# A twelve-block transformer kernel on Trainium2: the same steps in an order from a re-fitted planner

## Chip, cores and metric

One core of one Trainium2 chip. The metric is device time in microseconds (us) of one execution; the times of the kernel before are 1463.11, 1463.79 and 1463.74, median 1463.74.

## What is computed

Sixteen sequences of 128 tokens by 128 features pass through four layers of three blocks each (self-attention, cross-attention to a context of 128 x 96, feed-forward), all in fp32. Each block normalises x, scales and shifts it by values made from a condition vector of the sequence, computes, and adds the result to x:

```python
x = _L0(x, cond, ctx)   # 16 heads of 64, rotary positions on q and k; gelu feed-forward 128 -> 512 -> 128
x = _L1(x, cond, ctx)   # 16 heads of 8; gelu (tanh form)
x = _L2(x, cond, ctx)   # 16 heads of 64; a * gelu(gate)
x = _L3(x, cond, ctx)   # 16 heads of 8, normalised per head in self-attention; silu(a) * b; gated sums

attn = softmax(einsum('bhid,bhjd->bhij', q, k) * scale)
x = x + einsum('bhij,bhjd->bhid', attn, v).reshape(...) @ wo + bo
```

Sequences don't touch each other.

## The kernel before, in words

The blocks are numbered b = 0 to 11 and of four kinds: rope (0, 1), small (3, 4, 9, 10), flat (6, 7) and ff (2, 5, 8, 11). Six sets of SBUF buffers (STREAMS = 6) hold six sequences at a time; sequence s takes the set of s - 6. PSUM is eight banks of 512 columns, handed from step to step.

`steps_of(b, s)` lists the steps of a block of one sequence: for each its engine, a cost in us, the steps it waits for, the PSUM banks it fills and the one it empties. The steps of an attention block are: VectorE statistics (stats, aggr), GpSimd power of -1/2 (L1102) and bias row (xb, L1134), VectorE norm (L1282), TensorE transpose T (L765) and its modulated copy out of PSUM (ScalarE L1027 or VectorE L1340), TensorE products Q, K (L801), V (L817), scores S (L902 rope, L915 flat, L888 small), then for each of four groups of four heads: VectorE maximum (L1322), ScalarE exp with its sum (L1015), VectorE reciprocal (L1331), GpSimd or VectorE scaling prob (L1163, L1412), four TensorE transposes PT (L925) and the copy back (VectorE L1487 or ScalarE L1053); at the end TensorE's values O (L952) or MX (L939), the output product PJ (L966) and VectorE's sum (L1231, L1241). In rope blocks VectorE turns q and k with a sum on GpSimd (L1156). A feed-forward has U (L827), gelu or tanh on ScalarE, and D (L977).

S steps of rope and small blocks use the TensorE array in strips of 32 rows, those of flat blocks in strips of 64 rows, O in strips of 64 columns, MX in strips of 32 columns; all else uses it whole (`tiling_of`). A product of 128 columns in fp32 is two matmul records in the trace.

`schedule()` runs in Python when the program is written. It is a list scheduler: it keeps a modelled time at which each engine is free, and again and again, for each engine, picks the ready step with the smallest start minus LEAN times rank; of the engines' picks the earliest start is placed. The rank is the modelled length of the longest chain behind the step, less AGE per sequence number, plus FAVOUR for the kind of step and TURN for the sequence. KEEP says how many banks must stay open beside those that a step fills; AHEAD how far a scores step may run ahead of ScalarE. For some steps two engines may be taken (`takers`), and the scheduler's pick decides. Out come ORDER, one fixed list of steps per engine, and the banks. Each engine's block of the program walks its list, waiting on the semaphores that count the other engines' finished steps (`fresh` leaves out a wait that an earlier one covers). SP issues the loads of a later sequence and the stores in the order of the sums in VectorE's list. What the planner's times say is never used on the chip: only the order is.

The planner of before adds, to the start of a step, its cost, a tail by engine (`tail_of`) and the time SIGHT until a waiting engine sees it.

Of the kernel before, what the change touches and what calls it, by code (L numbers as in the profile page):

```python
# [33 lines left out]
for _n, _w in [("ident", 128), ("neghalf", 1), ("cos", 128), ("sin", 128), ("negsin", 128), ("center", 128),  # L34
# [31 lines left out]
FAVOUR = {  # L66
    (POOL, "RK", "rope"): -14, (POOL, "inverse", "small"): 44, (POOL, "power", "ff"): 26,
    (POOL, "prob", "rope"): -46, (POOL, "xb", "ff"): -96, (POOL, "xb", "small"): 8, (ACTE, "O", "flat"): 62,
    (ACTE, "O", "rope"): -2, (ACTE, "U0", "ff"): -28, (ACTE, "V", "rope"): 2, (ACTE, "exp", "flat"): -28,
    (ACTE, "exp", "rope"): -176, (ACTE, "exp", "small"): -28, (PE, "G", "small"): 48, (PE, "K", "rope"): -18,  # L70
    (PE, "MX", "small"): -16, (PE, "O", "flat"): -2, (PE, "O", "rope"): -24, (PE, "PJ", "rope"): -6,
    (PE, "PT", "flat"): -2, (PE, "PT", "rope"): 10, (PE, "Q", "small"): 2, (PE, "S", "flat"): -4,
    (PE, "S", "rope"): 12, (PE, "S", "small"): 90, (PE, "T", "flat"): -66, (PE, "T", "rope"): -4,
    (PE, "T", "small"): 2, (PE, "V", "flat"): 2, (PE, "V", "rope"): -40, (PE, "V", "small"): -30,
    (PE, "VAR", "small"): 46, (DVE, "CT", "rope"): 174, (DVE, "FOLD", "small"): 78, (DVE, "HC", "small"): 166,
    (DVE, "K", "flat"): -68, (DVE, "K", "rope"): -22, (DVE, "K", "small"): -124, (DVE, "PT", "flat"): 10,
    (DVE, "PT", "rope"): 52, (DVE, "Q", "flat"): 200, (DVE, "T", "ff"): 98, (DVE, "T", "flat"): -4,
    (DVE, "T", "small"): 42, (DVE, "U1", "ff"): 68, (DVE, "V", "small"): 4, (DVE, "VAR", "small"): 22,
    (DVE, "aggr", "flat"): 32, (DVE, "aggr", "rope"): -154, (DVE, "factors", "small"): -32,
    (DVE, "heads", "small"): -26, (DVE, "max", "small"): -34, (DVE, "norm", "ff"): 6, (DVE, "norm", "rope"): -12,  # L80
    (DVE, "rcp", "rope"): -14, (DVE, "rcp", "small"): 100, (DVE, "squares", "small"): 114,
    (DVE, "stats", "rope"): -200, (DVE, "sum", "ff"): -28, (DVE, "sum", "flat"): 96, (DVE, "sum", "small"): 8}
# [3 lines left out]
    (PE, "D", "ff"): 1, (PE, "FOLD", "small"): 3, (PE, "G", "small"): 4, (PE, "HC", "small"): 1,  # L86
    (PE, "K", "flat"): 2, (PE, "K", "rope"): 2, (PE, "KV", "small"): 1, (PE, "MODA", "rope"): 3,
    (PE, "MODB", "rope"): 1, (PE, "MX", "small"): 1, (PE, "O", "flat"): 2, (PE, "O", "rope"): 1,
# [9 lines left out]
def steps_of(b, s):  # L98
# [9 lines left out]
    if (b, s) == (0, 0):  # L108
        for part, products, sums in (("MODA", 0.45, 1.3), ("MODB", 4.4, 3.6)):
            add(PE, part, products, fills=(part,))  # L110
            add(DVE, part, sums, (PE, part), empties=part)
# [9 lines left out]
    elif OUT_ROW[b] is not None:  # L121
        add(POOL, "xb", 0.41, *before)
# [222 lines left out]


def schedule():

# [1276 lines left out]
```

## Time and profile before

| what | value |
|---|---|
| median of three runs | 1463.74 us |
| profiled execution, span | 1463.5 us |
| instructions | 40756 |
| TensorE, matmul records busy | 1392.6 us (95%) |
| TensorE, weight loads busy | 1162.2 us (79%) |
| VectorE busy | 1317.9 us (90%) |
| ScalarE busy | 1136.5 us (78%) |
| GpSimd busy | 867.6 us (59%) |
| mean granted clock of TensorE | 0.992 |

The profile has for each instruction a record with start and length. PE is TensorE's matmuls, PEld its weight loads, DVE VectorE, ACT ScalarE, POOL GpSimd, SP the engine that issues most DMAs. A record can be longer than the time until the next one starts, since the engines are pipelined. "Idle before" is the gap ahead of an instruction, with what ended it behind the arrow; "x8" behind a row is the number of instructions that it merges.

### The profile page before, as it was taken

The page shows a single profiled execution, that of the slowest core. Times are in us where ns is not written, and L with a number is a line of the kernel's source. Part 1 is how long each engine was busy: PE and PEld are TensorE (multiplying, and loading weights), DVE is VectorE, ACT ScalarE, POOL GpSimd, SP SyncE. Part 2 cuts the span into 40 slices and gives each one's busy share as a digit, 9 for nine tenths or more (in the row PEclk, how much of TensorE's full clock was granted, in tenths as well). Part 3 has the DMA queues.
Part 4 walks back from the last instruction along what each step waited for, and adds up shares of the span by engine and source line. Part 5 has one row for each costly group of instructions (what it writes and reads, how often), then busy time and mean ns, then how long its engine had stood idle before and what let it go on. Part 6 is the DMA issues. An engine that isn't in the chain of part 4 may idle for free.

```text
span 1463.5 us, 40756 instructions
## 1 busy us (share of the span) xinstructions
PE 1392.6 (95%) x15146; PEld 1162.2 (79%) x15146; DVE 1317.9 (90%) x3619; ACT 1136.5 (78%) x4910; POOL 867.6 (59%) x985
## 2 busy tenths in 40 slices
PE   6999899999999999999999999999999999999987
PEld 6888688887878788778887887788877888888855
DVE  7988989989999998898899999999999898899797
ACT  2667879767787888797788858658789888879685
POOL 5655744646676674663556577776675453556463
PEclk9999999999999999999999999999999999999989
DMA  9300000000000000000000000000000000000000
GB/s 292 131 2 2 2 2 7 2 13 8 13 7 4 9 2 2 1 8 2 7 7 8 18 9 8 12 4 9 2 2 2 2 2 7 12 2 7 13 7 6
DMA packets 17558, 23.83 MB, mean 16 GB/s; under 512 B 4672, under 2 KB 13904, under 8 KB 17360
## 3 DMA queue, kind: packets, MB, share of 16 engines
q1 hardware_dynamic: 15664, 17.49, 4.0%
q10 hardware_dynamic: 1696, 3.72, 0.7%
q8 instruction: 121, 1.98, 0.6%
q14 instruction: 77, 0.63, 0.1%
HBM read 20.13 MB, written 1.07 MB: 14 GB/s over the span
## 4 chain that ended last, share of the span: by engine, by line
PE 60%; DVE 24%; ACT 10%; POOL 3%; issue 1%; ACTq 0%; DMA 0%; SPq 0%; DVEq 0%
PE ps L801 11%; PE ps L925 10%; ACT E L1015 7%; DVE negmax L1322 6%; PE ps L952 6%; PE ps L817 5%; PE ps L966 5%; PE ps L827 5%; PE ps L888 4%; PE ps L902 3%; DVE E L1487 3%; PE ps L977 3%; PE ps L939 2%; POOL E L1163 2%; PE ps L915 2%; DVE E L1390 2%
## 5 line engine op out<-in xcount | busy, mean ns | idle before, releaser
L1015 ACT ACTIVATE E<-ps,negmax 128x128 f32<-128x128 f32 x2048 | 730.4, 430 | 55.4 <-DVE negmax L1322 51.2
L1163 POOL TENSOR_TENSOR E<-E,rinv 128x512 f32<-128x512 f32 x456 | 482.4, 1067 | 259.1 <-DVE rinv L1331 257.4
L1015 ACT ACTIVATION_READ_ACCUMULATOR E<-ps,negmax 128x1 f32 x2048 | 541.9, 270 | 0.0
L1322 DVE TENSOR_REDUCE negmax<-ps 128x4 f32<-128x512 f32 x512 | 331.4, 681 | 26.7 <-PE ps L888 12.7
L925 PE MATMUL ps<-consts,E 128*128 128x128 f32 x2048 | 294.7, 279 | 17.4 <-POOL E L1163 7.0
L925 PEld LDWEIGHTS ps<-consts,E 128*128 128x128 f32 x2048 | 231.0, 143 | 87.7 <-POOL E L1163 36.6
L1053 ACT ACTIVATE E<-ps 128x512 f32<-128x512 f32 x243 | 149.5, 633 | 105.0 <-PE ps L925 104.3
L1487 DVE COPY E<-ps 128x512 f32<-128x512 f32 x269 | 180.6, 682 | 10.7 <-PE ps L925 9.1
L1156 POOL TENSOR_TENSOR E<-E,prod 128x512 f32<-128x512 f32 x117 | 148.6, 1277 | 49.5 <-DVE prod L1393 36.3
L1102 POOL TENSOR_TENSOR rstd<-ve,consts 128x1 f32<-128x1 f32 (+1 forms) x192 | 110.2, 576 | 110.5 <-DVE ve L1275 103.2
L952 PE MATMUL ps<-E,VV 128*64 128x128 f32 x2048 | 132.2, 277 | 2.7 <-ACT E L1015 1.4
L952 PEld LDWEIGHTS ps<-E,VV 128*64 128x64 f32 x2048 | 109.9, 137 | 20.5 <-issue 6.0
L1134 POOL TENSOR_TENSOR xb<-X,rows 128x128 f32<-128x128 f32 x124 | 56.7, 458 | 112.8 <-DVE X L1231 107.0
L827 PE MATMUL ps<-hT,w_f 128*128 128x128 f32 x768 | 100.7, 279 | 2.5 <-ACT hT L1027 1.7
L827 PEld LDWEIGHTS ps<-hT,w_f 128*128 128x128 f32 x768 | 91.8, 192 | 9.5 <-ACT hT L1027 3.7
L1027 ACT ACTIVATE hT<-ps,mod 128x128 f32<-128x128 f32 x99 | 45.5, 470 | 67.5 <-PE ps L765 67.0
L1331 DVE RECIPROCAL rinv<-sums 128x4 f32<-128x4 f32 x512 | 83.7, 170 | 8.9 <-ACT E L1015 7.4
L1390 DVE TENSOR_TENSOR E<-ps,consts 128x512 f32<-128x512 f32 x128 | 87.1, 681 | 2.0 <-PE ps L801 1.5
L888 PE MATMUL ps<-E 32*128 32x512 f32 x512 | 74.6, 652 | 5.1 <-DVE E L1460 2.0
L939 PE MATMUL ps<-E,VV 128*32 128x128 f32 x2048 | 75.5, 279 | 3.7 <-DVE E L1487 2.5
L977 PE MATMUL ps<-w_f,E 128*128 128x128 f32 x512 | 68.7, 279 | 2.7 <-DVE E L1526 2.7
L1282 DVE TENSOR_SCALAR xn<-X,mv,rstd 128x128 f32<-128x128 f32 x176 | 65.4, 376 | 6.4 <-POOL rstd L1102 6.1
(154 smaller groups left out, 2745.4 us busy)
## 6 DMA issues: line engine op xcount, KB each, us to landing
VV<-all_gates SPq DMA_DIRECT2D x16, 192.0 KB, 3.0
w_f<-res_f SPq DMA_DIRECT2D x6, 256.0 KB, 10.5
w_cq<-res_cq SPq DMA_DIRECT2D x2, 512.0 KB, 9.8
w_co<-res_co SPq DMA_DIRECT2D x2, 512.0 KB, 12.9
w_f<-res_f SPq DMA_DIRECT2D x2, 512.0 KB, 8.4
out_x<-X SPq DMA_DIRECT2D x16, 64.0 KB, 1.5
E<-in_x SPq DMA_DIRECT2D x15, 64.0 KB, 1.8
w_ck<-res_ck SPq DMA_DIRECT2D x2, 384.0 KB, 11.1
```

Source lines behind the costliest of these rows:

```text
L801: last = mm(bank(u, j * N, (j + 1) * N), wt[:, t * 128:(t + 1) * 128], src, start=True, stop=True)
L827: last = mm(bank(u, j * N, (j + 1) * N), wt[:, t * 128:(t + 1) * 128], hT[p][:, :], start=True, stop=True)
L888: last = mm(bank(unit), small_q[p][q0:q0 + 32, :], small_k[p][q0:q0 + 32, :, :], start=True, stop=True)
L925: last = nc.tensor.transpose(bank(u, j * N, (j + 1) * N), E[p][:, T4 * g + j, :], c("ident"))
L952: last = mm(ps[p0:p0 + DH, u[0], j * N:(j + 1) * N], VV[p][:, t * 128 + p0:t * 128 + p0 + DH], E[p][:, T4 * g + j, :], start=True, stop=Tr ...
L1015: last = nc.scalar.activation(E[p][:, h, :], bank(u, j * N, (j + 1) * N), ACT.Exp, bias=negmax[p][:, h:h + 1], accum_out=sums[p][:, h:h + 1])
L1053: nc.scalar.activation(E[p][:, T4 * g:T4 * g + T4, :], bank(u).rearrange("p (t n) -> p t n", t=T4), ACT.Copy).then_inc(done[ACTE], 1)
L1156: tt(rot, rot, prod[:, m % 2, :], ALU.add).then_inc(done[POOL], 1)
L1163: tt(e, e, rinv[p][:, T4 * g:T4 * g + T4].unsqueeze(2).broadcast_to([N, T4, N]), ALU.mult).then_inc(done[POOL], 1)
L1322: nc.vector.tensor_reduce(negmax[p][:, T4 * g:T4 * g + T4], bank(u).rearrange("p (h m) -> p h m", h=T4), AX, ALU.max, negate=True).then_in ...
L1390: tt(E[p][:, T4 * g:T4 * g + T4, :], bank(u).rearrange("p (t n) -> p t n", t=T4), c("cos").unsqueeze(1).broadcast_to([128, T4, N]), ALU.mult)
L1487: nc.vector.tensor_copy(flat(E[p][:, T4 * g:T4 * g + T4, :]), bank(u)).then_inc(done[DVE], 1)
```

## The change

Only the planner changes; what each step does is as it was. The constants of waiting and of tiling changes, the durations, the form of the priorities and the loop that places steps are other. FAVOUR and KEEP go by block number instead of kind; NUDGE adds to the rank of a sequence's block, per class of engine (TensorE, VectorE and GpSimd, ScalarE), anew in each stretch of 300 placed steps (24 stretches).

```diff
-SIGHT = {PE: 0.06, DVE: 0.04, ACTE: 0.04, POOL: 0.085}
-OWN_RESULT = 0.03
-REACH = {PE: 0.22, DVE: 0.12, ACTE: 0.17, POOL: 0.12}
-TABLE_LOAD = 1.45
+WAIT = {PE: 0.323, DVE: 0.128, ACTE: 0.142, POOL: 0.118}
+SECOND_WAIT = 0.062
+TABLE_LOAD = 1.283
 PORT_SWITCH = 0.04
-FIRST_STEP = 5.0
-WINDOW, PHASE, IDLE_BELOW, BUSY_FROM, HALVED = 3.413, 1.0, 0.4, 0.8, 1.95
-ENTER_TILED = {"row32": 0.094, "row64": 0.094, "col32": 0.12, "col64": 0.1}
-LEAVE_TILED = {"row32": 0.1, "row64": 0.1, "col32": 0.114, "col64": 0.151}
-AGE = 14.8
-TURN = [0, 0, 0, -9, -4, 2, 5, -3, 7, 1, -13, -3, 0, -8, 13, 24]
-AHEAD = {"flat": 2.4, "rope": 4.0}
-LEAN = {PE: 0.00173, DVE: 0.0, ACTE: 0.0, POOL: 0.0}
+WINDOW, PHASE, IDLE_BELOW, BUSY_FROM, HALVED = 3.413, 0.9, 0.4, 0.8, 1.95
+ENTER = {"col64": 0.131, "col32": 0.137, "row64": 0.179, "row32": 0.179, "whole": 0.166, "turned": 0.12}
+LEAVE = {"whole": 0.03, "row32": 0.0, "col32": 0.0, "col64": 0.02, "row64": 0.02}
+AGE = 15.465501949025398
+TURN = [28.51320733855761, 6.258415519971328, -9.461246619389597, ...
+AHEAD = {"flat": 11.306008264835151, "rope": 33.05555600487674}
+LEAN = {PE: 0.0026508594628530248, DVE: 0.00019118938131162518, ACTE: 0.00031220983686491556, POOL: 0.00010025918061590955}
...
-    (PE, "S", "rope"): 12, (PE, "S", "small"): 90, (PE, "T", "flat"): -66, (PE, "T", "rope"): -4,
+    (PE, "S"): {0: 10.67732649753611, 1: 7.928157573419999, 10: 91.76177652784082, 3: 117.34681041529592, 4: 159.94039682265787, 6: 64.05805106415693, 7: -3.1238799473189833, 9: 106.9877745970074},
...
-    (PE, "S", "flat"): 2, (PE, "S", "small"): 2, (PE, "T", "flat"): 1, (PE, "T", "small"): 2, (PE, "U1", "ff"): 2,
+    (PE, "S"): {0: 2, 10: 2, 3: 2, 4: 3, 6: 2, 7: 1, 9: 3}, (PE, "T"): {0: 1, 1: 1, 10: 2, 11: 1, 4: 3, 5: 1, 7: 1},
...
+STRETCH = 300
+CLASS = {PE: 0, DVE: 1, POOL: 1, ACTE: 2}
+NUDGE = {
+    0: {
+      (0, 0): (0, 31, -109), (0, 1): (-34, 163, -16), (0, 2): (88, 16, 0), (0, 3): (27, 0, 78), (0, 4): (0, -1, 0),
...
-            add(PE, "S0", 1.9, *[(POOL, "R" + n) for n in ("Q0", "K0", "Q1", "K1")], fills=("S0", "S1", "S2", "S3"))
+            add(PE, "S0", 1.817, *[(POOL, "R" + n) for n in ("Q0", "K0", "Q1", "K1")], fills=("S0", "S1", "S2", "S3"))
...
-            add(PE, f"S{2 * i}", 0.98, (DVE, f"Q{i}"), (DVE, f"K{i}"), fills=(f"S{2 * i}", f"S{2 * i + 1}"))
+            add(PE, f"S{2 * i}", 0.893, (DVE, f"Q{i}"), (DVE, f"K{i}"), fills=(f"S{2 * i}", f"S{2 * i + 1}"))
...
-        add(ACTE, f"exp{g}", 1.372, (DVE, f"max{g}"), empties=f"S{g}")
+        add(ACTE, f"exp{g}", 1.398, (DVE, f"max{g}"), empties=f"S{g}")
...
-    return {DVE: 0.32, ACTE: 0.25} if step in ("T", "CT") else {DVE: 0.24, ACTE: 0.25} if step == "PV" else {}
+    return {DVE: 0.298, ACTE: 0.35} if step in ("T", "CT") else {DVE: 0.24, ACTE: 0.259} if step == "PV" else {}
...
+def wait_of(key, engine):
+    step = key[1]
     if engine == PE:
-        if step == "PJ":
-            return 0.23
-        return 0.21 if step[0] == "O" else 0.18 if step in ("K", "Q", "RS", "PJ0", "PJ1") else 0.17
-    if engine == ACTE:
-        return 0.175 if step[:3] == "exp" or step[0] == "O" or step[:2] == "PT" else 0.14
-    return 0.08 if engine == DVE else 0.04
+        return 0.277 if is_transpose(key) else 0.337 if step[0] == "S" else 0.294 if step[:2] == "MX" \
+            else 0.288 if step[0] == "O" else WAIT[PE]
+    return 0.148 if engine == DVE and step in ("T", "CT") else WAIT[engine]
...
-        return {"MODA": 4.5, "K0": 8.0, "K1": 8.0, "Q0": 9.5, "Q1": 9.5, "V0": 11.0, "V1": 11.0, "MODB": 22.0}.get(step, 0.0)
+        return {"MODA": 6.3, "K0": 15.0, "K1": 15.0, "Q0": 16.5, "Q1": 16.5, "V0": 18.0, "V1": 18.0, "MODB": 29.0}.get(step, 0.0)
...
+        if len(end) % STRETCH == 0:
+            nudges = NUDGE.get(len(end) // STRETCH, {})
+            rank = {key: stable[key] + nudges.get(key[2:], (0, 0, 0))[CLASS[key[0]]] for key in cost}
...
-                score = (start + 0.0 - LEAN[e] * rank[key], -rank[key], index[key])
+                score = (start + dislike - LEAN[e] * rank[key], -rank[key], index[key])
```

In the new loop a step that waits for another engine starts WAIT after that engine's end (`wait_of`), for a bank likewise, and on TensorE SECOND_WAIT later when two waits are new; `switch` adds LEAVE of the old and ENTER of the new tiling; `dislike` is 0 throughout.

## Rows read from the trace of the kernel before

**Rows 1.** The page: span and busy time, share, count by engine.
```profile
span 1463.5 us, 40756 instructions
...
PE 1392.6 (95%) x15146; PEld 1162.2 (79%) x15146; DVE 1317.9 (90%) x3619; ACT 1136.5 (78%) x4910; POOL 867.6 (59%) x985
```

**Rows 2.** Busy us by stretch: PE, PEld, DVE, ACT, POOL; clock, DMA share, GB/s.
```profile
0.00:14.20 14.20, 1.48 (x5) 1.11 (x5) 4.81 (x29) 1.96 (x3) 2.49 (x8) 1.00 0.81 247
14.20:60.00 45.80, 45.59 (x491) 41.46 (x491) 42.51 (x133) 23.20 (x108) 31.49 (x32) 0.93 0.79 260
60.00:1400.00 1340.00, 1295.11 (x14189) 1083.71 (x14187) 1219.22 (x3325) 1069.88 (x4603) 805.99 (x915) 1.00 0.02 6
400.00:500.00 100.00, 95.60 (x1080) 78.34 (x1082) 96.92 (x263) 79.26 (x338) 68.28 (x71) 1.00 0.03 6
1200.00:1300.00 100.00, 99.12 (x1008) 85.03 (x1008) 86.86 (x239) 81.98 (x325) 49.17 (x61) 1.00 0.02 8
1400.00:1440.00 40.00, 33.88 (x297) 22.50 (x296) 35.64 (x96) 31.19 (x157) 22.86 (x26) 0.83 0.01 3
1440.00:1464.00 24.00, 16.54 (x167) 13.40 (x167) 15.72 (x41) 10.29 (x43) 4.72 (x6) 0.95 0.03 10
```

**Rows 3.** Groups of TensorE matmul records: busy us, mean ns, idle before.
```profile
L925 PE MATMUL ps<-consts,E 128*128 128x128 f32 x2048 | 294.7, 279 | 17.4 <-POOL E L1163 7.0 <-ACT E L1015 2.4 <-DVE rinv L1331 1.8
L952 PE MATMUL ps<-E,VV 128*64 128x128 f32 x2048 | 132.2, 277 | 2.7 <-ACT E L1015 1.4 <-DVE E L1487 1.1
...
L888 PE MATMUL ps<-E 32*128 32x512 f32 x512 | 74.6, 652 | 5.1 <-DVE E L1460 2.0 <-DVE VV L1444 0.8 <-DVE hT L1340 0.7
...
L915 PE MATMUL ps<-E 64*128 64x128 f32 x1024 | 66.8, 279 | 0.4 <-DVE X L1231 0.2
L902 PE MATMUL ps<-E 32*128 32x128 f32 x2048 | 66.0, 276 | 3.1 <-DVE E L1487 0.8 <-ACT E L1015 0.7 <-DVE rinv L1331 0.6
L817 PE MATMUL ps<-w_wv,hT 128*128 128x512 f32 x128 | 63.6, 599 | 0.0
```

**Rows 4.** Timeline around a wait of TensorE: start us, length us, instructions merged.
```profile
704.14 0.81 ACT L1027 ACTIVATE hT<-ps,mod 128x128 f32<-128x128 f32 x2 [2.59 <-PE ps L765]
...
704.65 0.97 PEld L827 LDWEIGHTS ps<-hT,w_f 128*128 128x128 f32 x8 [0.68 <-ACT hT L1027]
704.65 1.16 PE L827 MATMUL ps<-hT,w_f 128*128 128x128 f32 x8 [0.44 <-ACT hT L1027]
...
705.65 1.06 PE L801 MATMUL ps<-hT,w_cq 128*128 128x128 f32 x8
...
706.54 1.06 PE L801 MATMUL ps<-ctxT,w_ck 96*128 96x128 f32 x8
```

**Rows 5.** Timeline of TensorE's matmuls across changes of tiling.
```profile
38.43 1.02 PE L817 MATMUL ps<-w_wv,hT 128*128 128x512 f32 x2
39.38 2.07 PE L902 MATMUL ps<-E 32*128 32x128 f32 x64
41.38 0.65 PE L925 MATMUL ps<-consts,E 128*128 128x128 f32 x4
41.96 1.09 PE L952 MATMUL ps<-E,VV 128*64 128x128 f32 x16
42.99 0.66 PE L925 MATMUL ps<-consts,E 128*128 128x128 f32 x4
43.48 1.02 PE L817 MATMUL ps<-w_wv,hT 128*128 128x512 f32 x2
44.34 0.83 PE L966 MATMUL ps<-w_wo,E 128*128 128x128 f32 x6
```

**Rows 6.** Waits, whole kernel: who <- for whom: us, times, longest us.
```profile
PEld ps L925 <- POOL E L1163: 36.6, 73, 1.5
```

**Rows 7.** The chain that ended last, one of ScalarE's pieces: start us, us.
```profile
574.32 5.71 ACT E L1015 x32
```

**Rows 8.** The page: DMA issues of the input loads: KB each, us to landing.
```profile
E<-in_x SPq DMA_DIRECT2D x15, 64.0 KB, 1.8
```

More of the change, by code:

```diff
@@ L313, in kind_of @@
     engine, step, b, _ = key
-    return engine, step if step in ("U0", "U1") else step.rstrip("0123"), KIND[b]
+    return engine, step if step in ("U0", "U1") else step.rstrip("0123"), b
 class Clock:
@@ L328, in is_halved, with run @@
         return self.halved[w]
-    def run(self, t, work):
+    def run(self, t, work, counts):
         while work > 1e-12:
@@ L336, in run @@
             if can >= work:
-                self.busy[w] += work / speed
+                self.busy[w] += work / speed * counts
                 t += work / speed
@@ L340, in run @@
             else:
-                self.busy[w] += until - t
+                self.busy[w] += (until - t) * counts
                 work -= can
@@ L344, in run, with problem @@
         return t
-def schedule():
+def problem():
     cost, after, fills, empties, users, way = {}, {}, {}, {}, {}, {}
@@ L399, in make_ready, with begin @@
         for e in cost_on[key]:
-            known[key, e] = max([end[a] + (SIGHT[e] if placed[a] != e else OWN_RESULT if e != PE else -1e9)
-                                 for a in after[key]] + [arrival(key)])
+            known[key, e] = max([end[a] for a in after[key] if not (e == PE and placed[a] == PE)] + [-9.0]) + wait_of(key, e)
             ready[e].append(key)
+    def begin(key, e, banks):
+        t = known[key, e]
+        waits = {}
+        for a in after[key]:
+            if placed[a] != e:
+                waits[placed[a]] = max(waits.get(placed[a], 0), done[a])
+        for i in banks:
+            if emptied[i] is not None:
+                t = max(t, vacant[i] + wait_of(key, e))
+                a = emptied[i]
+                waits[placed[a]] = max(waits.get(placed[a], 0), done[a])
+        if turning[key] and len(turned) >= 2:
+            t = max(t, end[turned[-2]] + wait_of(key, e))
+        able = free[e]
+        if e == PE:
+            able += switch(array, tiling[key], key)
+            if t > able and sum(waits[f] > covered[e, f] for f in waits) > 1:
+                t += SECOND_WAIT
+        elif e == ACTE and table_for[key] not in (None, table):
+            able += TABLE_LOAD
+        start = max(able, t, arrival(key))
+        if port[key] and e == DVE and pool_from <= start - 0.06 < pool_to:
+            start = pool_to + PORT_SWITCH
+        return start, waits
     for key in cost:
@@ L441, in schedule @@
         placed[key] = e
-        free[e] = clock.run(start, cost[key]) if e == PE else start + cost_on[key][e]
-        end[key] = free[e] + tail_of(key, e)
+        for f in waits:
+            covered[e, f] = max(covered[e, f], waits[f])
+        free[e] = clock.run(start, cost[key], 0.13 if key[1] == "MODB" else 1.0) if e == PE else start + cost_on[key][e]
+        end[key] = free[e]
         order[e].append(key)
+        done[key] = len(order[e])
         array = tiling[key] if e == PE else array
```

245 lines of the change are left out of this document (143 added, 102 removed), and 120 rows, old and new, of the table NUDGE.

## Prediction

> **What bounds the kernel now.** I read the page's busy shares first [rows 1], then the busy times by stretch [rows 2], then the groups of TensorE lines [rows 3], then the timeline of single TensorE steps [rows 4, 5], then who waited [rows 6], and the pace of ScalarE's exps and of the input loads [rows 7, 8]. The page gives TensorE as 95% busy and VectorE as 90% [rows 1], which looks as if 71 us of TensorE were free. It is more. In a stretch where steps follow with no wait, a step of 8 matmul records of 128 columns starts 0.89 us after the one before it, so a record costs 0.111 us [rows 4]; its own record is 0.28 us long, because a record also spans its time in the pipeline [rows 3]. So I count work by records times spacing. Of 15146 records, 2048 (L952) and 1024 (L915) run two abreast in the array, 2048 (L939, as many as L902's, whose row stands for both), 2048 (L902) and 512 four times wider ones (L888) four abreast, and 256 (L817, in three groups of 128, 64 and 64, of which one stands) have 512 columns [rows 3] and cost 0.43 us each (a V step of two takes 0.86) [rows 5]. In records of 128 columns one abreast that is: L925 2048, L952 1024, L915 512, L939 512, L902 512, L888 512, the other lines 5162; 10282 x 0.111 = 1141 us, and 256 x 0.43 = 110, in all 1251 us of pure streaming.
>
> Between steps that use the array whole and those that use it in strips the array must be changed. A V step takes 0.86 us ahead of a whole step and 0.95 ahead of a strip step (+0.09); a rope S step (64 records four abreast, 16 x 0.111 = 1.78) takes 2.00 until the next one starts, an O step (8 x 0.111 = 0.89) takes 1.03 (+0.22 and +0.14) [rows 5]. The order that the scheduler of before writes has 550 such changes, half in and half out (275 x 0.09 + 275 x 0.16) = 69 us. The start costs 12.7 us (14.2 less 1.5 busy) [rows 2]. Against the span, 1463.5 - 1251 - 69 - 13 = **130 us of waits on TensorE**, nearly twice what its idle shows. One reason is in [rows 4]: after a wait the weight load and the matmul begin together at 704.65, and the next step starts 1.00 us later, not 0.89. Each wait costs 0.11 us more than its gap, since the load that normally lies under the matmul before is bare.
>
> In the steady part, 60 to 1400, nobody else is at its limit for long: VectorE is busy for 91% of it, and for 97% of its fullest 100 us, ScalarE for 80%, GpSimd for 60% [rows 2]. The waits are many small ones, above all of the transposes of the probabilities (L925) on GpSimd's scaling (L1163), 36.6 us in 73 waits [rows 6].
>
> **The change part by part.** No instruction is added but semaphore waits where the order differs, and the choice of engine for the steps that two engines may take. What moves is the order on four engines, the banks, and through VectorE's order the DMA issues of SP. Terms against the profiled execution (1463.5 us; the median of the runs, 1463.74, is 0.2 above it):
>
> Start: the loads decide it (DMA share 0.81 until 14.2 us, then TensorE has work without a break to 60: 45.59 busy of 45.80 [rows 2]). The new table of arrivals moves the planner's origin to that of the trace (K0 from 8.0 to 15.0). Value 0, bounds -2 to +2.
>
> Durations and waits of the planner. From ScalarE's start of the first of two Ts (704.14) to the TensorE step behind it is 0.51 us and to the step after that 1.51 [rows 4]. The old planner lays 0.25 + 0.14 + 0.06 + 0.893 = 1.34 there, the new one 0.35 + 0.323 + 0.893 = 1.57. So the old plan ran 0.17 short at every such handover and its order is tight where the chip is late; the new one is 0.06 long. It can't be priced by itself: it is the reason to believe that the new order keeps what it plans. An exp step (four heads; 16 heads in a row take 5.71 us, 1.43 for four [rows 7]) is planned at 1.398 instead of 1.372.
>
> The steady part. The yardstick is weight-load busy time, a fixed amount of work whatever the order. From 60 to 1400, all at full clock, it is 1083.7 us in 1340, a rate of 0.809 [rows 2]. The best 100 us (1200 to 1300) run at 0.850. If all ran so, 1083.7 / 0.850 = 1275, 65 us less: the lower bound. The upper bound of this term is a loss, sized with the rival on scores below. That stretch has a light mix, VectorE only 87%, so I don't take all of it; a search with a priority per block and per sequence in each 300 steps has what it takes to fill local holes, so I take half, **-33 us**.
>
> The end. From 1400 on weight loads are 22.50 + 13.40 = 35.9 us of 64, rate 0.56; in 1400 to 1440 TensorE's granted clock was 0.83, after it had been idle in pieces: loss by waits and by the lower level together [rows 2]. Here only small attention blocks and feed-forwards of the last sequences are left, each a chain over three engines. At 0.85 the 35.9 us would take 42, 22 less; but the last 14 us or so are one sequence's chain, which no order shortens. New start offsets per sequence (TURN) let them end more staggered. Half: **-10 us**; bounds 0 and -22.
>
> Tiling changes: how many the new order has is not known. The new planner charges 0.209 + 0.166 for a way in and out of row strips, the rows say 0.09 + 0.22 with 0.04 of it in the step [rows 5]; it avoids them somewhat more than they are worth. 20 fewer pairs would give 20 x 0.25 = 5 us, counted inside the steady term. Moved DMAs: SP waits for VectorE's sums in VectorE's own order, so a wait there can't overtake; an input load queued behind an earlier sum needs 1.8 us to land [rows 8], while the sequence that holds the buffers still has its last block to do when the load is issued. Value 0; bound above, 1.8 us for each of the 10 sequences that follow another, 18 us, if every one came that late and nothing else were ready.
>
> Sum: 1463.5 + 0 - 33 - 10 = 1420 us.
>
> On TensorE's headroom the rows give 5% by matmul records and 21% by weight loads [rows 1]. The Trainium skill, Perfetto Trace Analysis, section Identifying the Most-Contended Engine, says that matmul busy time is not a good measure of the distance to the roofline and that the weight loads' busy share is. By the matmul share the lowest time would be 1393 us, by the other well under 1300; the trace here agrees that the first hides waits, by [rows 4].
>
> **Rivals.** *The holes fill nearly everywhere.* Steady -65 and end -22 give 1377 at the extreme; at a rate of 0.84 (1083.7 / 0.84 = 1290, -50) and -17 at the end it is 1396 us. For it: the old planner was wrong by a known sort of error. Against it: VectorE's 1317.9 us of records leave little slack at 1377 (96%).
>
> *VectorE binds.* In 400 to 500 it is at 97% while weight loads run at 0.78 [rows 2]; there no order of TensorE helps, and only what moves from VectorE to ScalarE does. The new table also makes ScalarE's T dearer (0.35 for 0.25), which pushes steps onto VectorE. If half of the steady part is of this kind, the steady term is -10 and the end -5: 1448 us.
>
> *Scores too early, slower.* A score step (S) fills four of the eight PSUM banks (two in flat blocks), and they come free only after ScalarE's exps, 1.43 us a bank [rows 7]. The limit by which a score step may run ahead of ScalarE goes from 2.4 to 11.3 us (flat) and from 4.0 to 33.1 (rope), which is nearly none. TensorE then finds no bank for the transposes and projections that feed the others. There are 160 such steps; each that comes too early costs TensorE one bank's exps, 1.43 us. The forecast gain of 43 us is gone at 30 of them, and at 42 of them (one in four) the time is 1420 + 60 = 1480 us. Against it: the planner counts banks exactly and KEEP asks for more of them to stay open ahead of some scores (blocks 4 and 9: 3 instead of 2; block 0: 2 instead of none).
>
> *The clock falls in more places.* From 60 to 1400 it stood at full; it fell only at the start and after 1400, where TensorE had holes [rows 2]. A stretch like 1400 to 1440 loses 0.17 x 40 = 7 us. Should the new order bunch transposes with holes between, seven such stretches would undo the gain: 1420 + 48 = 1468 us. The Trainium skill, TensorE: Matmul & The Clock Gate, Part 4, holds that transposes do not count as busy the same way for the clock; the trace shows full clock over 2048 of them, mixed with other work.
>
> *The order hardly differs in effect.* Same holes in other places: 1463 us.
>
> **How the numbers follow.** A measurement of this kernel tells 0.2% (2.9 us) from no change. Forecast (1400 to 1440): 0.50. Nearly all holes: 0.10. VectorE binds (1440 to 1461): 0.20. No effect: 0.07. Scores too early: 0.10. Clock: 0.03. So faster 0.80, same 0.07, slower 0.13. The range goes from 1392, which leaves out half of the second case (0.05), to 1464, which leaves out the slower ones and part of the no-effect case (0.15).
>
> **What would show it.** Right: TensorE weight loads above 82% of the span, the rate from 60 to 1400 at 0.825 to 0.84, L925's waits on L1163 (36.6 us, 73 times) clearly down, the last 64 us at a rate of 0.65 or better, full clock until some 60 us before the end. VectorE binding: its share at 93% or more with TensorE's waits moved to VectorE's copies. Scores too early: TensorE waiting for ScalarE (L1015), now hardly in the list. Wrong altogether: a rate at or below 0.809 in the steady part.

## The result and the profile after

The median went from 1463.76 to **1451.7 us** (four runs each, 1451.31 to 1452.01), a ratio of 0.9917 with a 95% interval of 0.9903 to 0.9931: faster by 12 us, or 0.8%. The forecast was 1420 in 1392 to 1464. The direction was right and the time lies in the range; the gain is under a third of the 43 us forecast. The profiled execution spans 1449.7 us.

The page after, span and busy times by engine, against [rows 1]:

```profile
span 1449.7 us, 40683 instructions
PE 1384.8 (96%) x15146; PEld 1160.9 (80%) x15146; DVE 1295.8 (89%) x3571; ACT 1129.2 (78%) x4913; POOL 905.0 (62%) x1021
```

VectorE has 48 instructions fewer and GpSimd 36 more: the planner gave GpSimd 485 of the scalings prob (L1344 now) where the old one gave it 456. Busy times by stretch after, columns as in [rows 2]:

```profile
0.00:14.20 14.20, 2.05 (x8) 1.70 (x8) 5.10 (x34) 1.96 (x3) 2.87 (x9) 1.00 0.81 257
14.20:60.00 45.80, 44.52 (x444) 37.97 (x445) 41.33 (x127) 20.36 (x82) 31.65 (x31) 0.93 0.76 258
60.00:1400.00 1340.00, 1300.59 (x14340) 1093.02 (x14338) 1210.04 (x3309) 1076.97 (x4687) 849.71 (x960) 1.00 0.02 6
400.00:500.00 100.00, 95.35 (x1063) 76.47 (x1063) 96.36 (x275) 85.09 (x387) 71.94 (x78) 1.00 0.03 9
1200.00:1300.00 100.00, 99.42 (x1009) 85.63 (x1009) 89.24 (x239) 76.84 (x350) 56.70 (x67) 1.00 0.02 6
1400.00:1440.00 40.00, 31.70 (x316) 22.95 (x313) 34.65 (x93) 28.37 (x141) 20.24 (x22) 0.91 0.01 3
1440.00:1464.00 24.00, 5.94 (x48) 5.30 (x46) 4.68 (x13) 1.53 (x3) 0.55 (x1) 0.99 0.03 8
```

Read by the yardstick of the prediction, weight-load busy time, with 0.81 as its usual rate:

| stretch | loads before | loads after | worth |
|---|---|---|---|
| 0 to 60 | 42.57 | 39.67 | 2.90 / 0.81 = 3.6 us lost |
| 60 to 1400 | 1083.71, rate 0.809 | 1093.02, rate 0.816 | 9.31 / 0.81 = 11.5 us won |
| 1400 to the end | 35.90 in 63.5 us | 28.25 in 49.7 us | 19.2 us over 35.90 / 0.81 before, 14.8 after: 4.4 us won |
| all | 1162.2 | 1160.9 | 1.2 / 0.81 = 1.5 us less load time |

Together 13.8 us, as between the spans. The stretch of best rate hardly moved (0.856 for 0.850), and the worst one, 400 to 500, got worse (0.765 for 0.783). Who made TensorE wait, after (engine, line, who was waited for: us, times, longest), against [rows 6]:

```profile
PEld ps L1106 <- POOL E L1344: 36.9, 77, 1.6
...
PEld ps L946 <- DVE xn L1463: 21.3, 36, 1.6
...
PEld ps L946 <- DVE cn L1465: 10.9, 5, 7.4
```

L1106 is L925 of before, L1344 is L1163: the wait that should have gone down stayed. L946 is the transpose T (L765), L1463 the norm of VectorE (L1282). That pair changed. First the norm of before, then that of after (its line's instructions: shortest, median and longest in ns, and who waited for it):

```profile
L1282 DVE TENSOR_SCALAR xn<-X,mv,rstd x176: 313/339/1284, 53.7 to 1454.4; 128x128 f32<-128x128 f32 x176
...
who waited for it (us, times):
  PEld ps L765: 11.7, 27
```

```profile
L1463 DVE TENSOR_SCALAR xn<-X,mv,rstd x176: 309/340/1356, 66.0 to 1441.1; 128x128 f32<-128x128 f32 x176
...
who waited for it (us, times):
  PEld ps L946: 21.3, 36
```

The same instruction on data of the same shape, usually 0.34 us, lasts up to 1.36 us, and TensorE's wait for it has nearly doubled. Counting the records of both norms (x and context) that are over 0.12 us longer than the median of their line gives 21 with 11.0 us in excess before, and 46 with 22.5 us after; over all of VectorE's lines it is 32 us before and 43 after. Each of the 39 long ones among the norms of x (L1463) ends 0.078 to 0.088 us after the end of a GpSimd step. The timeline of one of them after (start, length, engine, line, in brackets the idle time before):

```profile
1147.11 1.03 DVE L1593 TENSOR_TENSOR E<-E,rinv 128x512 f32<-128x512 f32 x1
...
1147.55 0.99 POOL L1283 TENSOR_TENSOR rstd<-ve,consts 128x1 f32<-128x1 f32 x1
...
1148.56 1.04 POOL L1344 TENSOR_TENSOR E<-E,rinv 128x512 f32<-128x512 f32 x1
1148.58 1.10 DVE L1463 TENSOR_SCALAR xn<-X,mv,rstd 128x128 f32<-128x128 f32 x1
...
1149.73 0.14 PEld L946 LDWEIGHTS ps<-consts,xn 128*128 128x128 f32 x1 [1.25 <-DVE xn L1463]
1149.73 0.33 PE L946 MATMUL ps<-consts,xn 128*128 128x128 f32 x1 [1.01 <-DVE xn L1463]
```

GpSimd ends the power step on which this norm waits at 1148.54 and goes on with a scaling at 1148.56. The norm starts at 1148.58 and ends at 1149.68, 0.08 after GpSimd's step instead of 0.34 after its own start. It was held by GpSimd, and TensorE went 1.25 us without a weight load and 1.01 without a matmul.

It goes the other way round too: the power step took 0.99 us for its usual 0.55, as VectorE's scaling with two SBUF inputs (L1593) was running when it began. Counted as above, GpSimd's records are 16 us over their medians before and 16 after, so this side doesn't tell the two orders apart.

The Trainium skill, SBUF — State Buffer, section SBUF: two separate sides, says that VectorE and GpSimd share one port pair as an exclusive lock: the one that starts first keeps it for its whole instruction, if VectorE's is in a two-port mode, or has two SBUF inputs while GpSimd's reads SBUF. The trace agrees for the hold itself, by these rows. That the norm then needs only 0.08 us more, and not its 0.34, is what the trace adds; and in 9 of the 39 the record of GpSimd's step begins after the norm's, by up to 0.14 us, so the starts of the records don't tell which came first at the port.

**What the planner knew of it.** The planner has a rule for just this. The new form is:

```python
        if port[key] and e == DVE and pool_from <= start - 0.06 < pool_to:
            start = pool_to + PORT_SWITCH
...
        if e == POOL:
            pool_from, pool_to = start, free[e]
```

It knows one GpSimd step, the last one placed, and it sees no hold by a step that began less than 0.06 us before VectorE's. The old form has the first of these gaps and not the second: it compares `start` itself. The planner's own end for its order (MODELLED) is 1408.7 us for the kernel after, 41 us under the trace; in it 24 steps are held, for 3.7 us in all.

By the planner's own times, of the 39 norms that are held on the chip 19 (9.2 of their 17.6 us) start while an older GpSimd step is running and a newer one has been placed. 8 (5.7 us) start within 0.06 us behind the start of the last one. 4 start up to 0.11 us ahead of GpSimd's next step. The case above is of this kind: the plan lays the norm 0.07 us before the scaling, and on the chip the scaling came 0.02 us before the norm. 3 are counted by the rule and 5 meet no GpSimd step in the plan. So a norm that lands in a row of GpSimd steps is mostly planned as free.

That is the theory, **the port theory**: the new order is full of places that the plan takes for free and where the chip holds VectorE, so it gives back there a part of what it had won. The old planner's end for its own order is 1409.9 us, 54 under the trace, or some 47 when its arrivals, 7 us earlier, are laid on the new ones. So the whole distance between plan and chip is no larger for the new order, and what the theory has to show is that the holds cost it more. The rivals: the plan's timing is short everywhere (tails, waits), so that every order loses the same; VectorE as such binds, so that any of its work is worth as much as the holds; the nudges are worth nothing on the chip.

### The profile page after: what moved, and what is told of

Read it like the earlier page. It is cut to its first block, busy times and chain, and to the rows that moved or that the text cites. A ratio compares the mean times of both kernels' runs of the same rounds, so it can differ in the third digit from the quotient of the medians.

```text
span 1449.7 us, 40683 instructions
## 1 busy us (share of the span) xinstructions
PE 1384.8 (96%) x15146; PEld 1160.9 (80%) x15146; DVE 1295.8 (89%) x3571; ACT 1129.2 (78%) x4913; POOL 905.0 (62%) x1021
## 4 chain that ended last, share of the span: by engine, by line
PE 61%; DVE 25%; ACT 9%; POOL 3%; issue 1%; ACTq 0%; DMA 0%; SPq 0%; DVEq 0%
PE ps L1106 11%; PE ps L982 10%; PE ps L1147 6%; DVE negmax L1503 6%; PE ps L1133 6%; ACT E L1196 6%; PE ps L998 4%; PE ps L1008 4%; PE ps L1069 3%; PE ps L1096 3%; PE ps L1120 3%; PE ps L1083 3%; DVE E L1668 2%; PE ps L1158 2%; DVE E L1571 2%; DVE xn L1463 2%
## 5 line engine op out<-in xcount | busy, mean ns | idle before, releaser
L1196 ACT ACTIVATE E<-ps,negmax 128x128 f32<-128x128 f32 x2048 | 725.4, 417 | 68.5 <-DVE negmax L1503 67.4
L1344 POOL TENSOR_TENSOR E<-E,rinv 128x512 f32<-128x512 f32 x485 | 505.8, 1053 | 256.3 <-DVE rinv L1512 254.6
L1196 ACT ACTIVATION_READ_ACCUMULATOR E<-ps,negmax 128x1 f32 x2048 | 521.6, 257 | 0.0
L1106 PE MATMUL ps<-consts,E 128*128 128x128 f32 x2048 | 290.8, 279 | 11.4 <-POOL E L1344 5.8
L1106 PEld LDWEIGHTS ps<-consts,E 128*128 128x128 f32 x2048 | 230.2, 142 | 73.3 <-POOL E L1344 36.9
L1234 ACT ACTIVATE E<-ps 128x512 f32<-128x512 f32 x243 | 143.2, 618 | 81.8 <-PE ps L1106 80.7
L1337 POOL TENSOR_TENSOR E<-E,prod 128x512 f32<-128x512 f32 x124 | 158.5, 1285 | 58.2 <-DVE prod L1574 41.0
L1283 POOL TENSOR_TENSOR rstd<-ve,consts 128x1 f32<-128x1 f32 (+1 forms) x192 | 114.1, 596 | 65.1 <-DVE ve L1456 50.3
L1512 DVE RECIPROCAL rinv<-sums 128x4 f32<-128x4 f32 x512 | 81.8, 167 | 11.6 <-ACT E L1196 10.5
L1463 DVE TENSOR_SCALAR xn<-X,mv,rstd 128x128 f32<-128x128 f32 x176 | 73.8, 424 | 9.9 <-POOL rstd L1283 9.5
L946 PE MATMUL ps<-consts,xn 128*128 128x128 f32 x192 | 54.6, 298 | 19.1 <-DVE cn L1465 10.0
```

The lines of the kernel that those rows point to most:

```text
L1106: last = nc.tensor.transpose(bank(u, j * N, (j + 1) * N), E[p][:, T4 * g + j, :], c("ident"))
L1196: last = nc.scalar.activation(E[p][:, h, :], bank(u, j * N, (j + 1) * N), ACT.Exp, bias=negmax[p][:, h:h + 1], accum_out=sums[p][:, h:h + 1])
L1234: nc.scalar.activation(E[p][:, T4 * g:T4 * g + T4, :], bank(u).rearrange("p (t n) -> p t n", t=T4), ACT.Copy).then_inc(done[ACTE], 1)
L1337: tt(rot, rot, prod[:, m % 2, :], ALU.add).then_inc(done[POOL], 1)
L1344: tt(e, e, rinv[p][:, T4 * g:T4 * g + T4].unsqueeze(2).broadcast_to([N, T4, N]), ALU.mult).then_inc(done[POOL], 1)
```

## The experiments

**e1, no nudges.** Is what the plan gains kept on the chip at all?

```diff
-            nudges = NUDGE.get(len(end) // STRETCH, {})
+            nudges = {}
```

> The changed kernel, but its planner adds no nudge per sequence and stretch; all other constants and priorities as changed. The planner's own end time of this order is 1440.6 us (1408.7 with the nudges). Theory P (the planner forgets that GpSimd holds VectorE's port whenever GpSimd's next step follows at once, so every order of it is short by 40 to 50 us): 1480 to 1500 us, best guess 1492, with some 130 VectorE steps held. Rival V (the nudges only fit the plan and are worth nothing on the chip): 1452 us, as the changed kernel.

Measured 1483.13 us, ratio 1.0134 (1.0119 to 1.0149). The planner's end is 1440.6, 32 us over that of the kernel after, and the profiled spans differ by 32 too (1482.0 and 1449.7). The nudges are worth on the chip what they are worth in the plan, and both plans are 41 us short. That refutes the last rival; a plan that is short everywhere would give the same. Of VectorE's records some 70 are over 0.12 us longer than usual, where 130 held steps were expected. Without the nudges the new planner is worse than the old one, by 19 us.

**e2, a planner that remembers.** e1 with a port rule that looks at GpSimd's last four steps:

```diff
-        if port[key] and e == DVE and pool_from <= start - 0.06 < pool_to:
-            start = pool_to + PORT_SWITCH
+        if port[key] and e == DVE:
+            for began, ended in pools[-4:]:
+                if began <= start - 0.06 < ended:
+                    start = ended + (0.061 if ended - start < 0.12 else PORT_SWITCH)
```

> As e1, but the planner remembers the last four GpSimd steps when it asks whether VectorE's port is held. Its own end time is then 1502.2 us. Theory P: the chip agrees with the plan for the first time, 1502 us within 6. Rival T (the 41 us between plan and chip of the changed kernel come from TensorE's waits and tiling changes, and the port has no part in it): 1502 + 41 = 1543 us.

Measured 1519.67 us, ratio 1.0384 (1.0368 to 1.0399). Neither theory's figure: the plan says 1502.2, the profiled span is 1517.9, and the gap between plan and chip falls from 41 to 16 us. That fits a port rule worth some 25 of the 41, but it is read from two orders that differ, and the edit closes the gap of 0.06 us together with the memory. A planner told more of the truth finds a much worse order, though, as its priorities were tuned to the other rule. Telling it is no remedy by itself.

**e3 and e4, the norm without the second port.** In the kernels after and before, both norms are written as a maximum over an axis of one element, which copies. Left out: the subtraction and the scaling.

```diff
-last = ts(xn[p][:, :], src, mv[p][:, 0, 0:1], rstd[p][:, 0:1], ALU.subtract, ALU.mult)
+last = nc.vector.tensor_reduce(xn[p][:, :], src.rearrange("p (f o) -> p f o", o=1), AX, ALU.max)
```

> The changed kernel's order, with VectorE's norm made as a maximum over an axis of one element, which copies x and leaves out the subtraction and the scaling; the waits are the same. Such a step reads one tensor through one port, so a running GpSimd step should not hold it. It is some 0.07 us longer by itself. Theory P: norm records of 0.4 us at most instead of up to 1.36, and 1437 us (12 to 15 less than the changed kernel). Rival T: no record gets shorter, the longer step costs 2 to 8 us, 1454 to 1460 us.

> The same edit in the kernel before, with its order. Theory P: its order loses less to the port at the norm (14 norms held by over 0.12 us against 37 after), so it gains less: 1457 to 1460 us, and the gap to e3 is 20 to 23 us instead of 12. Rival T: 1466 to 1472 us, gap 12.

Measured: after 1429.84 us (0.9767, 0.9751 to 0.9784), before 1456.69 (0.9952, 0.9938 to 0.9967). The edit is worth 22 us in the new order and 7 in the old, and the gap between the two orders grows from 12 to 27 us. The gain in the new order is larger than forecast (12 to 15 us), and so is the gap (20 to 23). No norm is long any more, and TensorE's wait for it is halved. The norm of e3:

```profile
L1463 DVE TENSOR_REDUCE xn<-X x176: 249/276/289, 64.2 to 1421.0; 128x128 f32<-128x128 f32 x176
...
who waited for it (us, times):
  PEld ps L946: 10.7, 23
```

But the record is also 0.06 us shorter than a free norm (276 ns for 340), 192 times, so this alone doesn't settle it.

**e5 and e5b, the same data with a plain copy.** The control: same copy, but an instruction that GpSimd can hold. Left out as in e3.

```diff
-last = ts(xn[p][:, :], src, mv[p][:, 0, 0:1], rstd[p][:, 0:1], ALU.subtract, ALU.mult)
+last = nc.vector.tensor_copy(xn[p][:, :], src)
```

> The kernel after, with both norms written as a plain copy of the same 128x128 (and 128x96) data (left out: subtraction and scaling, as in e3). Control for e3, where the one-port form was also 0.064 us shorter a record. Port theory: a copy between two SBUF tensors is still held by GpSimd, so norm records of over 0.9 us stay (some 30 of 192) and the time stays at 1440 to 1453 us. Length theory (e3 gained because its records were shorter, or because the copy is free of the arithmetic): within 5 us of e3's 1430 us.

> The same edit in the kernel before (left out: subtraction and scaling). Port theory: 1455 to 1464 us, holds at some 14 norms stay, so the gap between before and after stays at 9 to 15 us. Length theory: e4's 1457 us and a gap of 27 us.

Measured: after 1440.42 us (0.9843, 0.9827 to 0.9859), before 1456.23 (0.9952, 0.9937 to 0.9967). The norm of e5:

```profile
L1463 DVE COPY xn<-X x176: 191/218/1289, 64.9 to 1430.9; 128x128 f32<-128x128 f32 x176
...
who waited for it (us, times):
  PEld ps L946: 15.1, 30
```

The copy is held as the norm was (up to 1.29 us), and it is shorter than e3's one-port form when nobody holds it, 218 ns against 276. If length were what counts, e5 would beat e3. It is slower, by (0.9843 - 0.9767) x 1463 = 11 us, with some 3 us of uncertainty. In the old order the two forms have the same ratio, 0.9952. So the holds at the norms are worth **about 11 us in the new order and 0 within 3 in the old one**, and both figures are low, as e3's form is the longer one, by 11 us of records in all. The copies of e5 and e5b are 23 us shorter than the norms and win 11 and 7 us; at that rate the 11 us of records hide another 5 us in the new order and 3 in the old, an estimate. That the rest of e3's and e4's gain, 11 and 7 us, is the shorter record is what remains, not what a run shows by itself. What GpSimd loses doesn't enter: its records are 17 us over their medians in e5 and 18 in e3. The gap between the orders is 16 us here, just over the 9 to 15 expected and far from the length theory's 27; of copies of x over 0.9 us there are 12, not some 30. (e5's records of that norm that are over 0.12 us longer than their median are 39, with 18.1 us in excess, as in the kernel after, 39 with 17.6.)

**e6 and e7, as much work taken off VectorE in the same chain, without a port.** The statistics of x are taken over 16 of its 128 features (the other 112 are left out of mean and variance). It stands two steps ahead of the norm, and its record goes from 285 to 170 ns, 22 us of records in all (the page's busy time of VectorE falls by 15 us in e6 and by 17 in e7).

```diff
-nc.vector.bn_stats(st[p][:, 0, :], X[p][:, :]).then_inc(done[DVE], 1)
+nc.vector.bn_stats(st[p][:, 0, :], X[p][:, 0:16]).then_inc(done[DVE], 1)
```

> The kernel after, with the statistics of x taken over 16 of its 128 features (left out: the other 112 features in mean and variance). It shortens 192 steps of VectorE that stand in the same chain as the norm (statistics, power, norm, transpose) by about 0.11 us each, 22 us of VectorE in all, and touches no port. e3 took 34 us off VectorE's records in that chain and gained 22 us. VectorE theory (any work of VectorE ahead of T is worth the same in the new order): 22/34 of e3's gain, 14 us, so 1438 us. Port theory: only what the shorter records give, at e4's rate (7 us for 22 us), so 1443 to 1448 us.

> The same edit in the kernel before. VectorE theory: 5 to 7 us off (1457 to 1459), so that the gap to after grows from 12 to about 19 us. Port theory: 5 to 8 us off, and the gap stays at 12 us within 4.

Measured: after 1448.27 us (0.9898, 0.9883 to 0.9913), before 1458.16 (0.9967, 0.9954 to 0.9980). The shorter statistics win 2.8 us in the new order and 4.9 in the old: just past the slow end of the port theory's range and far from VectorE's 14. The gap is 10 us, 12 within the noise, and doesn't grow. So not any work of VectorE counts: the same amount taken off the norms themselves wins 11 us (e5). What binds is when the norms end.

**e8, priorities found again with the port in the sum.** The planner of after with other values of its priorities only. They come from a hill-climb that minimises the end of a replay: the steps are taken in their fixed order with the planner's durations and waits, but a VectorE step that needs the port ends no earlier than whichever GpSimd step runs when it starts, and GpSimd waits for VectorE likewise. Its constants are fitted to the traces of before, after and e1 to e4. What such a replay gives is an estimate; for after it was 6 us short of the profiled span.

```diff
-AGE = 15.465501949025398
+AGE = 15.26526
-AHEAD = {"flat": 11.306008264835151, "rope": 33.05555600487674}
+AHEAD = {"flat": 4.8215, "rope": 44.596}
...
```

> The kernel after with its planner unchanged but its priorities (FAVOUR, KEEP, TURN, AGE, LEAN, AHEAD, NUDGE) found again: the search that set them minimised not the planner's own end but that of a replay of the resulting order with a rule for the port fitted to the traces (a step of VectorE that needs the port and starts, or would still be running, while a step of GpSimd runs ends with it). The planner's own end is the same as for the kernel after, 1408.8 us against 1408.7; the replay gives 1427.5 us against 1444.2 for after (chip 1449.7). Port theory: what separates plan and chip is the port, so the new order keeps most of the 17 us: 1428 to 1438 us. Rival (the planner's own figure tells what an order is worth, and the 41 us that the chip is over it are a constant of all orders): 1447 to 1453 us.

Measured 1441.71 us, ratio 0.9856 (0.9839 to 0.9872): 21.5 us under before and 9 under after, although the planner's own figure is the same as for after. It is more than the rival allows and less than the port theory asked. The trace doesn't show it as a gain at the holds: the x norms' excess is 16.2 us against 17.6, over all lines 40 against 43, and TensorE's wait for the norm is 20.3 us in 36 waits against 21.3 in 36. A part can be the clock. Within the span TensorE's lower clock stood for 17 us in the profiled execution of after and for 3.4 in this one, which is worth at most some 7 us; and the kernel after by itself took 1448.6 to 1449.4 us where the mean granted clock was 0.996 or more and 1454.6 to 1454.9 where it was 0.991 or less (e11). The stretch from 1400 to the end at 1439.3 runs at full clock (columns as in [rows 2]):

```profile
1400.00:1440.00 40.00, 29.52 (x314) 23.00 (x314) 31.27 (x87) 22.05 (x99) 15.30 (x19) 1.00 0.03 8
```

**e9, e8 with the one-port norm of e3** (left out as there).

> The order of e8 with both norms as one-port maxima over an axis of 1, as in e3 (left out: subtraction and scaling). Port theory: the search has already kept part of the norms clear of GpSimd, so the edit gains less than the 22 us that it gained in e3: 8 to 16 us. Rival (the edit's gain is the shorter record, whatever the order): 20 us or more again.

Measured 1425.41 us (0.9740, 0.9725 to 0.9754), 16.3 us under e8, where e3 was 22 under after. At the edge of what the port theory allows and under the rival's 20, but the difference to e3's gain, 5 us, is hardly beyond the noise: the search had priced in some of the holds at most.

**e10, an order judged by the replay alone**, with the kernel after run again beside it as e11.

```diff
-ORDER, BANK_OF, FILLS, PLACED, MODELLED = schedule()
+ORDER, BANK_OF, FILLS, PLACED, MODELLED = written_out()
```

> The kernel after with its planner taken out: order, engines and banks are written out as a list. The list comes from the planner with priorities found again (as in e8, with the port in the sum, now averaged over several replays with durations and the port's constants varied), and then from some hundred thousand trial moves of single steps, kept where the replay got shorter. The replay gives 1401.4 us for it, against 1427.5 for e8's order and 1444.2 for after (chip: 1439.3 and 1449.7); without any port it gives 1401.2, so next to nothing is lost by holds on the path. Port theory (what separates plan and chip is the port, and an order that is judged with it keeps what it is given): the replay was 6 us short for after and 12 for e8, so 1407 to 1420 us. Rival (the orders exploit the replay as they exploited the plan): e8 kept 9 of 17 us, and a half again gives 1428; up to 1440 us if nothing more is kept.

> The kernel after, unchanged, on the same chip as e10, so that the two can be compared directly. All theories: 1451 to 1453 us, a ratio of 0.990 to 0.993 to the kernel before.

Measured: e10 1421.89 us (0.9719, 0.9707 to 0.9732), after 1450.99 (0.9926, 0.9912 to 0.9940). 29 us under after and 41 under before, with the same steps; two thirds of what the replay promised, 2 us beyond the slow end of the port theory's range and better than the rival's half, 1428. How much of it is fewer holds and how much the longer search is not separated. The excess over all VectorE lines is 27 us (after: 43), at the norms 12.2 (22.5).

**e12 and e13, the control.** e8 and e10 changed two things at once: the port came into the sum, and there was more searching. Here the same number of moves starts from the order of after, once without the port in the replay and once with it (edit as in e10, other lists).

> The order of the kernel after, changed by trial moves of single steps (some hundred thousand, kept where a replay of the order got shorter), with the port left out of the replay. The replay without the port goes from 1409.2 to 1407.9 us; the same order replayed with the port gives 1473.8, against 1444.2 for after, since the moves ran it into more holds (replay: 38 us at the norms against 18). Port theory: slower than after by 20 to 35 us, 1470 to 1487 us, with the norms' excess at 30 us or more. Rival (what e10 won came from the moves as such, and the port is not what separates plan and chip): as after or a little better, 1440 to 1453 us.

> The pair to e12: the same start, the same moves and as many of them, with the port in the replay, which goes from 1444.2 to 1434.5 us. Port theory: about 10 us under after, less what a search wins on paper only (e8 kept half): 1438 to 1448 us. Rival: as e12 within 5 us.

Measured: e12 1471.53 us (1.0063, 1.0047 to 1.0080), e13 1456.22 (0.9950, 0.9935 to 0.9965). An order that a port-blind judgement calls 1 us better is 20 us worse than after on the chip: as the port theory had it. The norm of e12:

```profile
L1700 DVE TENSOR_SCALAR xn<-X,mv,rstd x176: 308/342/1247, 68.2 to 1460.8; 128x128 f32<-128x128 f32 x176
...
who waited for it (us, times):
  PEld ps L1183: 21.8, 33
  PE ps L1183: 11.0, 23
```

The excess at the norms is 31 us (22.5 in after) and 73 us over all of VectorE's lines (43). But e13 is a miss: 10 us under after was expected, it came 5 above, 21 us over its replay. Its excess is as in after (44 us). The rival, within 5 us of e12, fails as well. So the moves win on paper what isn't there also where the port is counted; 15 us between e12 and e13 is what counting the port was worth in this one pair, where the replay said 39. And as e13 is slower than after, the 29 us of e10 are not explained by the port in the sum alone: no run repeats e10's search without it.

**e14, e10's search run longer**, the replay averaged over six versions with varied durations.

> e10's order with a longer run of the same moves, averaged over six replays with durations varied by 4%. The replay gives 1386.8 us against 1401.4 for e10's order, which took 1421.9 on the chip. Port theory, with the share that was kept so far (the replay won 43 us from after to e10, the chip 29, two thirds): 10 us under e10, 1407 to 1416 us. Rival (what is left is paper gain): 1419 to 1424 us.

Measured **1406.50 us** (0.9616, 0.9601 to 0.9630): 57 us under before, 45 under after, half a us better than the near end of the port theory's range. The replay's 1386.8 is 18 us short, no more than for e10. This is the best version of the study, with the same steps. Its page, and its stretch from 60 to 1340 us with 1340 to the end:

```profile
span 1404.5 us, 40692 instructions
...
PE 1364.9 (97%) x15146; PEld 1158.9 (83%) x15146; DVE 1258.3 (90%) x3566; ACT 1181.5 (84%) x5019; POOL 826.3 (59%) x922
```

```profile
60.00:1340.00 1280.00, 1264.77 (x14139) 1080.08 (x14136) 1152.05 (x3240) 1109.84 (x4704) 765.26 (x854) 1.00 0.02 6
1340.00:1380.00 40.00, 32.29 (x328) 21.93 (x327) 37.94 (x109) 33.37 (x162) 23.43 (x25) 0.91 0.01 3
1380.00:1405.00 25.00, 20.19 (x206) 16.69 (x204) 19.16 (x54) 14.73 (x61) 8.83 (x12) 0.98 0.04 11
```

A rate of 0.844, what the prediction called nearly all holes filled. TensorE's waits for the scaling (L1580) and the norm (L1699) in it:

```profile
PEld ps L1342 <- POOL E L1580: 22.0, 41, 1.5
...
PEld ps L1182 <- DVE xn L1699: 9.6, 19, 2.0
```

For 36.9 and 21.3 us after. GpSimd has 38 scalings fewer than in the kernel after and is busy for 79 us less; ScalarE copies 298 of the 512 transposed groups out of PSUM instead of 243 and is busy for 52 us more. The excess is 26 us over all lines and 6.9 at the norms. So e14 differs from after in holds (17 us less in records) and in who does the work, and the 45 us between them aren't split up.

## Why the prediction came out as it did

- **What bounds the kernel.** TensorE, with small waits hidden in its 95%: borne out. e14 takes 57 us of them away with no instruction of TensorE less, and e6 shows that VectorE's work ahead of the norms is worth little.
- **The start, 0 within 2.** Missed: about 3.6 us lost by 60 us (39.67 us of weight loads for 42.57). I looked at the input loads only. Of this 1.18 us is a wait of TensorE for GpSimd's sum (L1337) ahead of a rope block's scores; where the rest is lost stays open. It isn't the clock. The prediction put the lower level at the start down to holes of TensorE. There were none before: it was busy for 10.00 of the 10 us from 30 to 40. In both kernels TensorE's clock stood at the lower of its two levels, 1.2 GHz, from 31 to 38 us, behind a run of products of 16 columns. The rows of before and then of after:

```profile
28.46 1.49 PE L758 MATMUL ps<-siluT,w_co 128*128 128x16 f32 x12
29.80 1.49 PE L758 MATMUL ps<-condT,w_wo 128*128 128x16 f32 x12
...
34.53 3.62 PE L801 MATMUL ps<-hT,w_wk 128*128 128x128 f32 x16
```

```profile
26.92 1.49 PE L939 MATMUL ps<-siluT,w_co 128*128 128x16 f32 x12
28.26 1.49 PE L939 MATMUL ps<-condT,w_wo 128*128 128x16 f32 x12
...
32.27 3.80 PE L1083 MATMUL ps<-E 32*128 32x128 f32 x64 [1.18 <-POOL E L1337]
```

And 30 to 40 us, before and then after, columns as in [rows 2]:

```profile
30.00:40.00 10.00, 10.00 (x70) 9.24 (x73) 9.34 (x38) 6.52 (x31) 6.96 (x8) 0.66 0.58 206
```

```profile
30.00:40.00 10.00, 8.82 (x100) 8.50 (x100) 6.63 (x32) 0.00 (x0) 2.60 (x3) 0.66 0.84 311
```

- **The steady part, -33.** This is the term that was mis-sized: it measured -11.5 us (rate 0.816, not 0.829), 21.5 of the 30 us by which the profiled span missed the forecast. I halved the distance to the best 100 us with no mechanism for the half. e14's 0.844 shows that the distance was there to be had; this planner's order doesn't get it. Nor did the two plans promise it: 1409.9 and 1408.7 us, with the arrivals 7 us later in the second, are about 8 us apart.
- **The step behind it.** The prediction took the new constants for "the reason to believe that the new order keeps what it plans". This failed: the order ends 41 us over its plan, hardly nearer than the old one (47). I priced one handover, found that it had become long enough, and took that for all of the plan. I passed over the port rule, which forgets GpSimd steps in both planners and in the new one also lets a step start within 0.06 us behind GpSimd's; a search makes use of just what its model gets wrong. The excess at the norms doubled, and there it costs 11 us or more (e5 against e3) where it had cost little (0 within 3, or 3 by the estimate). With e12, where moves blind to the port lose 20 us on the chip, this is shown as a cause. That it is the whole of what was missed is not: norms hold half of the excess, and the rest was never taken away by itself.
- **The end, -10.** Right in sign, too large: -4.4 us.
- **Tiling changes.** 529 for 550, half of the 20 pairs given as an example: 10.5 x 0.25 = 2.6 us.
- **The signs.** Weight loads are at 80% and not 82%, the rate from 60 to 1400 is 0.816, that of the last 64 us 0.56 as before, and L925's waits on L1163 are 36.9 us for 36.6. Only the clock is as forecast, full until 56 us before the end, and that was nearly so before. In e14 all came but one: the last 64 us run at 0.60, not 0.65.
- **The rivals.** "VectorE binds" gave 1448 us and is nearest in number, by luck: its share fell to 89% instead of rising to 93%, and 22 us taken off its statistics (e6) win 3. What binds is the moment at which its norms end. "Scores too early" didn't occur, as TensorE hardly waits for exp (L1196, 2.4 us at most in one row). Nor did the clock fall in more places: after 60 us the lower level stood for 10 us, from 1393 on, and before for 16, from 1400 on. The kernel of e2 did run at the lower level six times between 180 and 1160 us, and not all of its time is the order's. (Of the 2048 transposes that the prediction has at full clock, 31 ran at the lower level, at the start and the end.)
- **Moved DMAs, 0.** Nothing in the waits speaks against it.

**What stays open.** What the holds outside the norms cost (sums L1422 and scalings L1593 of two SBUF inputs, most of the 20 us that are left), what GpSimd's 16 us of holds by VectorE cost in either order, how much of e10's and e14's gain is the port, and why the replay is 5 us long for one order (e12) and 21 short for another (e13).

## What to carry to other kernels

When an order comes from a planner that a search has tuned, ask which rule of the planner the search can profit from, not only whether its constants are better: compare the plans' own ends with each other and with the trace, and look for records far over their line's median (here 1.36 us for 0.34). A hold is worth what waits behind it, little in one order and 11 us or more in another, so it must be in the sum by which orders are judged. And a search against a model keeps a part of what it promises (here 9 of 17, 29 of 43, 45 of 57 us, and once -5 of 10): run several of its orders.

## What the runs showed of the hardware

A norm held by GpSimd ends 0.08 us after GpSimd's step, not 0.34 after it (1149.68 and 1149.60 above; 0.078 to 0.088 us in all 39 held norms of x in the kernel after). In 9 of them the record of GpSimd's step begins up to 0.14 us after the norm's. A 128x128 fp32 copy from SBUF to SBUF took 218 ns with tensor_copy, 276 as a maximum over one element and 340 as a subtraction with scaling: of the two copies the slower one, which GpSimd can't hold, was the better one for the new order by 11 us. A power step of GpSimd, usually 0.55 us, took 0.99 when a two-input step of VectorE was running as it began. Statistics over 16 features took 170 ns and over 128 285, so that seven eighths of the elements are 0.115 us.
